# Masking half of the diagonal chunks of causal attention on GpSimd instead of TensorE

## The chip, the cores and the metric

The kernel runs on one core of one Trainium2 chip. A core has TensorE (PE, with its weight loads shown as PEld), VectorE (DVE), ScalarE (ACT), GpSimd (POOL) and SyncE (SP), each with its own queue of instructions, synchronised by semaphores. The metric is the device time of one execution in microseconds (us).

## The reference, cut to what matters

The input is 2 sequences of 1024 tokens of 128 features. The block is: half a mixture-of-experts feed-forward, causal attention with 16 heads of 64, half a feed-forward again, with layer norms between. The change touches only the mask:

```
scores = jnp.einsum('bhse,bhte->bhst', q, k)
causal = jnp.tril(jnp.ones((S, S), dtype=bool))
scores = jnp.where(causal, scores / jnp.sqrt(jnp.float32(E)), jnp.float32(-jnp.inf))
attn = jax.nn.softmax(scores, axis=-1)
out = jnp.einsum('bhst,bhte->bhse', attn, v)
```

## The kernel before, in words

The 2 x 16 heads are 32 heads for the kernel, and one *period* c of the attention loop does several things for several heads at once: the scores and exponentials of head c, the maxima of head c+2 (`S = q k` again, in coarse precision, reduced by DVE), the projection of q and k of head c+3, the values v of head c+1, and the product of probabilities and values of head c-1. Every second period also finishes the pair of heads c-3 and c-2: it transposes their outputs (L1306), copies the transposes to SBUF on ACT (`hpT`, L715) and multiplies by Wo (L1318).

A period is cut into 12 slots, one for each *chunk* of the transposed scores of head c. A chunk (`KCH`) is one block of 128 keys by up to 512 queries. Chunks 0 to 3 are 512, 384, 256 and 128 queries wide, 4 to 8 are 512 wide, and 9, 10 and 11 are 384, 256 and 128 wide. Chunks 0 to 3 and 8 to 11 begin on the diagonal (`DIAG`): their first 128 columns hold the triangle to be masked.

For chunk k the work goes through the engines so:

1. PE makes the scores in one of two PSUM banks, `S_BANK[k % 2]`: two matmuls of the chunk's width (L1263, L1264), and for a diagonal chunk a third, 128 columns wide, that adds a triangle of -1e30 (`identb` times `triT`, L1268). It waits for the exp of chunk k-2 (L1261).
2. ACT takes the exp into `p32[k % 6]`, f32 in SBUF (L695), then copies it to f16, `ph` (L705). In ACT's order the copy of chunk k-1 stands behind the exp of chunk k, and chunk 11's copy behind the next head's exp of chunk 0.
3. The rest `p32 - ph` goes to f16 as `pl`: on POOL (L559) for the eight chunks in `POOL_LO`, on DVE (L997) for chunks 0, 4, 6 and 10.
4. One period later PE multiplies `ph` and `pl` by the values (L1349 to L1351).

The order on each engine is written out by hand. On ACT the slots hold further work: `hh`, the high half of the projection (L667, slots 1 and 4), `mrows` (L710, slot 7), the two value copies `vh` and `v32` (L719, L723, slot 10), and in every second period `hpT` (L715, slots 1 and 3, behind the copy of the chunk before). On POOL a period is the eight subtractions in order of chunks, and then the low half of the values of the next head (L565). PE's two groups of transposes, in slots 1 and 3, write the same PSUM bank, so the second waits for `hpT` of the first (L1304).

Of the kernel before, what the change touches and what calls it, by code (L numbers as in the profile page):

```python
# [5 lines left out]
def macaron_block_kernel(nc, x, w1s, w1e, w2s, w2e, b1s, b1r, b2r, rw, rb, wq, wk, wv, wo, gamma, beta, out):  # L6
# [3 lines left out]
    ALU, ACT, AX = mybir.AluOpType, mybir.ActivationFunctionType, mybir.AxisListType  # L10

    P = 128
# [23 lines left out]
    KCH = [(j, P * j, 512 - P * j) for j in range(4)] + [(j, 512, 512) for j in range(4)] + \  # L36
          [(j, P * j, S - P * j) for j in range(4, QT)]
    NCH = len(KCH)
    POFF = [sum(c[2] for c in KCH[:k]) for k in range(NCH)]
    PW = sum(c[2] for c in KCH)  # L40
    KIDX = {(j, 0 if q0 < 512 else 1): k for k, (j, q0, n) in enumerate(KCH)}
    DIAG = [k for k, (j, q0, n) in enumerate(KCH) if q0 == P * j]
# [7 lines left out]
    assert len(QCH) == NCH and not any(by_width.values())  # L50
    BLOCKS = [(i, j) for i in range(QT) for j in range(i + 1)]
    BPS = len(BLOCKS) // NCH
    POOL_LO = [1, 2, 3, 5, 7, 8, 9, 11]
    MT_SLOT = 6
    PROJ_SLOTS = {0: 0, 3: 1}
# [34 lines left out]
    with ctx:  # L90
        def sb(name, shape, dt=f32):
            return ctx.enter_context(nc.sbuf_tensor(name, shape, dt))

        def sem(name):
            return ctx.enter_context(nc.semaphore(name))
# [79 lines left out]
        ph = [t[:, 0:PW] for t in probs]  # L175
        pl = [t[:, PW:2 * PW] for t in probs]
        NRING = 6
        p32 = [sb(f"p32_{i}", [P, 512]) for i in range(NRING)]
# [82 lines left out]
        ph_ready, pl_ready, pool_lo_ready = sem("ph_ready"), sem("pl_ready"), sem("pool_lo_ready")  # L261
        v32_ready, vl_ready = sem("v32_ready"), sem("vl_ready")
        aux_done, max_done, mhl_ready, mT_psum, mrows_ready, mrow_in = (sem(n) for n in
            ("aux_done", "max_done", "mhl_ready", "mT_psum", "mrows_ready", "mrow_in"))
        main_done, exp_done, pv_done, norm_done = (sem(n) for n in
            ("main_done", "exp_done", "pv_done", "norm_done"))
        hT_psum, hT_ready, wo_psum, y_ready = sem("hT_psum"), sem("hT_ready"), sem("wo_psum"), sem("y_ready")
        pool_step = sem("pool_step")

# [34 lines left out]
        def cnt(per, n, plus=0):  # L304
            return per * n + plus

        def wait_count(eng, s, v):

            if v > 0:
                eng.wait_ge(s, v)  # L310

        def pairs_to(n, per, plus=0):

            return per * (n // 2) + plus

        def wait_split(eng, c, k):

            while k < 0:
                c, k = c - 1, k + NCH
            if k in POOL_LO:  # L320
                wait_count(eng, pool_lo_ready, cnt(len(POOL_LO), c, POOL_LO.index(k) + 1))
            else:
                before = len([j for j in range(k) if j not in POOL_LO])
                wait_count(eng, pl_ready, cnt(NCH - len(POOL_LO), c, before + 1))

        def live(n):
            return 0 <= n < NHEADS

        def ends_pair(n):
            return live(n) and n % 2 == 1  # L330
# [3 lines left out]
        def projects(c):  # L334

            return live(c + 3) and c > EARLY[-1]
# [104 lines left out]
        def _(pool):  # L441
# [19 lines left out]
            for t in cum:  # L461
# [4 lines left out]
                                    pattern=[[1, P]], channel_multiplier=-1)  # L466
# [8 lines left out]
            for i in range(3):  # L475
                ins = nc.gpsimd.affine_select(out=chunk_of[:, :], in_=chunk_of[:, :], compare_op=ALU.not_equal,
                                              fill=W1_UP, base=-i * FC, pattern=[[-1, FC], [0, P]], channel_multiplier=1)
# [13 lines left out]
                                         pattern=[[-1, P]], channel_multiplier=1))  # L491
            link(nc.gpsimd.memset(triT[:, :], 0.0))
            link(nc.gpsimd.affine_select(out=triT[:, :], in_=triT[:, :], compare_op=ALU.is_ge, fill=NEG, base=0,
                                         pattern=[[1, P]], channel_multiplier=-1))
# [58 lines left out]
            def period(c):  # L553
                if live(c):

                    for k in POOL_LO:
                        n = KCH[k][2]
                        pool.wait_ge(ph_ready, cnt(NCH, c, k + 1))
                        nc.gpsimd.tensor_tensor(pl[c % 2][:, POFF[k]:POFF[k] + n], p32[k % NRING][:, 0:n],  # L559
                                                ph[c % 2][:, POFF[k]:POFF[k] + n],  # L560
                                                ALU.subtract).then_inc(pool_lo_ready, 1)
                if live(c + 1):

                    pool.wait_ge(v32_ready, cnt(1, c, 2))
                    nc.gpsimd.tensor_tensor(vl[(c + 1) % 4][:, :, :], v32[(c + 1) % 2][:, :, :],  # L565
                                            vh[(c + 1) % 4][:, :, 0:E], ALU.subtract).then_inc(vl_ready, 1)
# [16 lines left out]
        def _(act):  # L583
# [77 lines left out]
            def project_hi(c, g):  # L661

                act.wait_ge(proj_done, cnt(2, c, 6 + g + 1))
                if g == 0:

                    wait_count(act, stack_in, cnt(16 * 6, c, 2 * 16 * 6))
                nc.scalar.mul(hh[(c + 3) % 2][:, 512 * g:512 * g + 512], J_BANK[:, :],  # L667
                              1.0 / WA_UP).then_inc(hi_ready, 1)
# [17 lines left out]
            def period(c):  # L686
                for k in range(NCH):
                    if k - 1 in PROJ_SLOTS and projects(c):
                        project_hi(c, PROJ_SLOTS[k - 1])
                    if live(c):  # L690
                        j, q0, n = KCH[k]
                        act.wait_ge(main_done, cnt(NCH, c, k + 1))

                        wait_split(act, c, k - NRING)
                        nc.scalar.activation(p32[k % NRING][:, 0:n], S_BANK[k % 2][:, 0:n], ACT.Exp,  # L695
                                             scale=SCALE).then_inc(exp_done, 1)

                    k1, c1 = (k - 1) % NCH, c if k >= 1 else c - 1
                    if live(c1):
                        n = KCH[k1][2]  # L700
                        act.wait_ge(exp_done, cnt(NCH, c1, k1 + 1))
                        if k1 == 0:

                            wait_count(act, pv_done, cnt(2, c, -2))
                        nc.scalar.copy(ph[c1 % 2][:, POFF[k1]:POFF[k1] + n], p32[k1 % NRING][:, 0:n]).then_inc(ph_ready, 1)  # L705
                    if k == MT_SLOT + 1 and live(c + 1):

                        act.wait_ge(mT_psum, cnt(1, c, 2))
                        wait_count(act, mrow_in, cnt(16, c, 16))
                        nc.scalar.copy(mrows[:, :], J_BANK[:, :].bitcast(f16)[0:2 * QT, 0:P]).then_inc(mrows_ready, 1)  # L710
                    if k in T_SLOTS and ends_pair(c - 2):

                        q = T_SLOTS[k]
                        act.wait_ge(hT_psum, pairs_to(c - 2, 2, q + 1))
                        nc.scalar.copy(hpT[q][:, :], pair_banks(c, q)[0][:, :]).then_inc(hT_ready, 1)  # L715
                    if k == V_SLOT and live(c + 1):

                        act.wait_ge(v_psum, cnt(1, c, 2))
                        nc.scalar.mul(vh[(c + 1) % 4][:, :, 0:E], V_BANK[:, :].rearrange("p (t e) -> p t e", e=E),  # L719
                                      1.0 / WA_UP)  # L720

                        wait_count(act, vl_ready, cnt(1, c, 0))
                        nc.scalar.mul(v32[(c + 1) % 2][:, :, :], V_BANK[:, :].rearrange("p (t e) -> p t e", e=E),  # L723
                                      1.0 / WA_UP).then_inc(v32_ready, 1)
            for c in PERIODS:
                period(c)
            act.wait_ge(pl_ready, (NCH - len(POOL_LO)) * NHEADS)
            act.wait_ge(pool_lo_ready, len(POOL_LO) * NHEADS)
# [326 lines left out]
        def _(pe):  # L1055
# [194 lines left out]
            def period(c):  # L1250
                m = c - 1
                waited = set()
                for k in range(NCH):
                    if live(c):

                        j, q0, n = KCH[k]
                        b = c % 4
                        if k == 0:
                            pe.wait_ge(stack_in, cnt(16 * 6, c, 16 * 6))
                            pe.wait_ge(mrow_in, cnt(16, c, 16))  # L1260
                        wait_count(pe, exp_done, cnt(NCH, c, k - 1))  # L1261
                        dst, keys = S_BANK[k % 2][:, 0:n], slice(j * P, (j + 1) * P)
                        nc.tensor.matmul(dst, ks[b][:, keys], qs[b][:, q0:q0 + n], start=True, stop=False)  # L1263
                        last = nc.tensor.matmul(dst, km[b][:, keys], qm[b][:, q0:q0 + n], start=False,  # L1264
                                                stop=k not in DIAG)
                        if k in DIAG:

                            last = nc.tensor.matmul(S_BANK[k % 2][:, 0:P], identb[:, :], triT[:, :],  # L1268
                                                    start=False, stop=True)
                        last.then_inc(main_done, 1)  # L1270
                    if live(c + 2):

                        i, k0, n = QCH[k]
# [61 lines left out]
                    if live(m):  # L1335

                        for i, j in BLOCKS[BPS * k:BPS * (k + 1)]:
                            q = i // TB
# [60 lines left out]
```

## Time and profile before

| | |
|---|---|
| median of 3 executions | 876.08 us (875.7 to 878.91) |
| profiled execution | 876.16 us |
| its span | 874.3 us |
| busy PE, DVE, ACT, POOL | 750.3, 558.6, 518.6, 480.2 us |
| attention | about 240 to 672 us of the span |

The span is the time from the first to the last recorded instruction. Busy time is the time in which an engine has an instruction under way. A PE matmul's recorded length includes its way through the array; how long it holds the engine is seen from the start of the next one. In rows in order of time, the first number is the start, the second the length in us, and square brackets hold the idle time before it and who ended that.

### The profile page before, as it was taken

To read this page: it belongs to the slowest core of one execution; us is meant where nothing else is said; L and a number is where in the kernel's file an instruction comes from. 1 tells how busy PE (TensorE), PEld (TensorE's weight loads), DVE (VectorE), ACT (ScalarE), POOL (GpSimd) and SP (SyncE) were. 2 spreads that over 40 slices of the span, in tenths; PEclk is the share of its full clock that TensorE was granted. 3 is DMA by queue.
4 is the path that set the end of the run, shared out by engine and by line. 5 is a ranking of instruction groups with operands and counts; after the bars stand their busy time and mean duration, and the time that the engine had idled before them with its cause. 6 is when DMAs were issued, how large, how long until landed. Compare 5 with 4: busy or idle time off the path is not lost.

```text
span 874.3 us, 23830 instructions
## 1 busy us (share of the span) xinstructions
PE 750.3 (86%) x8852; PEld 554.5 (63%) x8852; DVE 558.6 (64%) x1466; ACT 518.6 (59%) x1178; POOL 480.2 (55%) x533
## 2 busy tenths in 40 slices
PE   1968999913699999999999999999998179899990
PEld 1737777712257777777777777777777156777770
DVE  5522444336688888888888888888875935233323
ACT  2340222223299989999899998999897333122222
POOL 5035777532056656566566656556565404477763
PEclk9987999965799999999999999999999559999995
DMA  6411111131331322313223131322300010111114
GB/s 217 129 50 62 47 53 53 38 108 25 85 74 42 72 62 51 74 39 75 52 61 74 39 74 42 72 63 51 74 3 3 6 42 1 32 52 53 54 44 153
DMA packets 35641, 52.46 MB, mean 60 GB/s; under 512 B 8460, under 2 KB 16908, under 8 KB 35532
## 3 DMA queue, kind: packets, MB, share of 16 engines
q1 hardware_dynamic: 30540, 40.71, 18.9%
q0 software_dynamic: 4992, 10.23, 3.7%
q8 instruction: 76, 1.25, 0.6%
q14 instruction: 33, 0.27, 0.1%
HBM read 17.33 MB, written 8.26 MB: 29 GB/s over the span
## 4 chain that ended last, share of the span: by engine, by line
PE 79%; DVE 7%; ACT 4%; DMA 3%; issue 3%; POOL 2%; SPq 1%; POOLq 0%; ACTq 0%; DVEq 0%
PE bank L1163 9%; PE bank L1279 7%; PE bank L1264 7%; PE bank L1263 7%; PE bank L1126 5%; PE bank L1349 4%; PE bank L1351 4%; PE bank L1350 4%; PE bank L1318 3%; PE bank L1150 3%; PE bank L1147 3%; PE bank L1114 3%; PE bank L1227 2%; PE bank L1152 2%; PE bank L1151 2%
## 5 line engine op out<-in xcount | busy, mean ns | idle before, releaser
L559 POOL TENSOR_TENSOR probs<-p,probs 128x512 f16<-128x512 f32 (+3 forms) x256 | 237.9, 943 | 161.3 <-ACT probs L705 161.1
L988 DVE TENSOR_REDUCE mpart<-bank 128x1 f32<-128x512 f32 (+3 forms) x384 | 208.1, 553 | 60.4 <-PE bank L1279 28.6
L695 ACT ACTIVATE p<-bank 128x512 f32<-128x512 f32 (+3 forms) x384 | 188.9, 492 | 21.9 <-PE bank L1264 10.0
L705 ACT CAST probs<-p 128x512 f16<-128x512 f32 (+3 forms) x384 | 195.4, 509 | 0.0
L1349 PE MATMUL bank<-vh,probs 128*128 128x65 f16 x1152 | 144.0, 195 | 0.3 <-POOL probs L559 0.3
L1350 PE MATMUL bank<-vls,probs 128*128 128x64 f16 x1152 | 143.9, 192 | 0.0
L1351 PE MATMUL bank<-vh,probs 128*128 128x65 f16 x1152 | 143.6, 193 | 0.0
L1279 PE MATMUL bank<-qsks 128*128 128x512 f16 (+3 forms) x384 | 126.6, 332 | 5.3 <-DVE mpart L988 4.0
L1263 PE MATMUL bank<-qsks 128*128 128x512 f16 (+3 forms) x384 | 125.4, 327 | 2.9 <-DMA qms<-mrows 1.5
L1264 PE MATMUL bank<-qms,km 66*128 66x512 f16 (+3 forms) x384 | 125.8, 328 | 0.0
L1349 PEld LDWEIGHTS bank<-vh,probs 128*128 128x128 f16 x1152 | 109.1, 97 | 18.6 <-POOL probs L559 0.5
L1350 PEld LDWEIGHTS bank<-vls,probs 128*128 128x128 f16 x1152 | 107.8, 99 | 15.4
L1351 PEld LDWEIGHTS bank<-vh,probs 128*128 128x128 f16 x1152 | 108.2, 97 | 0.0
L512 POOL DMA_INDIRECT ye<-v,dest x78 | 77.1, 988 | 46.5 <-DVE v L889 30.1
L997 DVE TENSOR_TENSOR probs<-p,probs 128x512 f16<-128x512 f32 (+1 forms) x128 | 88.7, 693 | 7.2 <-ACT probs L705 7.1
L630 ACT ACTIVATE p<-bank 128x512 f32<-128x512 f32 x40 | 23.9, 597 | 90.5 <-PE bank L1152 90.5
L630 ACT ACTIVATE qsks<-bank 128x512 f32<-128x512 f32 x38 | 22.7, 597 | 82.2 <-PE bank L1152 82.2
L1279 PEld LDWEIGHTS bank<-qsks 128*128 128x128 f16 x384 | 37.9, 99 | 45.1 <-DVE mpart L988 16.9
L880 DVE CAST v<-bank 128x128 f16<-128x128 f32 x78 | 22.7, 291 | 61.5 <-PE bank L1138 61.5
L889 DVE COPY v<-bank 128x128 f32<-128x128 f32 x78 | 22.7, 292 | 56.0 <-PE bank L1163 56.0
L1058 PE MATMUL bank<-identf,acc 128*128 128x128 f32 x48 | 12.1, 425 | 53.6 <-DVE acc L769 53.6
L1150 PE MATMUL bank<-v,w1h 128*128 128x128 f16 x312 | 57.1, 222 | 0.0
(194 smaller groups left out, 1839.1 us busy)
## 6 DMA issues: line engine op xcount, KB each, us to landing
qsks<-hh SPq DMA_DIRECT2D x96, 128.0 KB, 2.4
qms<-hh SPq DMA_DIRECT2D x32, 128.0 KB, 2.4
qsks<-ll SPq DMA_DIRECT2D x32, 128.0 KB, 2.4
km<-ll SPq DMA_DIRECT2D x32, 128.0 KB, 2.4
probs<-w1e SPq DMA_DIRECT2D x8, 256.0 KB, 6.0
xs<-acc SPq DMA_DIRECT2D x8, 256.0 KB, 2.4
w<-w2e SPq DMA_DIRECT2D x8, 256.0 KB, 4.4
hpair<-ye SPq DMA_DIRECT2D x4, 512.0 KB, 3.9
```

Source lines behind the costliest of these rows:

```text
L559: nc.gpsimd.tensor_tensor(pl[c % 2][:, POFF[k]:POFF[k] + n], p32[k % NRING][:, 0:n], ph[c % 2][:, POFF[k]:POFF[k] + n], ALU.subtract).then ...
L695: nc.scalar.activation(p32[k % NRING][:, 0:n], S_BANK[k % 2][:, 0:n], ACT.Exp, scale=SCALE).then_inc(exp_done, 1)
L705: nc.scalar.copy(ph[c1 % 2][:, POFF[k1]:POFF[k1] + n], p32[k1 % NRING][:, 0:n]).then_inc(ph_ready, 1)
L988: nc.vector.tensor_reduce(mpart[:, i, k0 // 512:k0 // 512 + 1], A_BANK[k % 2][:, 0:n], AX.X, ALU.max).then_inc(max_done, 1)
L997: nc.vector.tensor_tensor(pl[c2 % 2][:, POFF[k2]:POFF[k2] + n], p32[k2 % NRING][:, 0:n], ph[c2 % 2][:, POFF[k2]:POFF[k2] + n], ALU.subtrac ...
L1150: nc.tensor.matmul(h, w1h[:, w], high, start=False, stop=False)
L1263: nc.tensor.matmul(dst, ks[b][:, keys], qs[b][:, q0:q0 + n], start=True, stop=False)
L1264: last = nc.tensor.matmul(dst, km[b][:, keys], qm[b][:, q0:q0 + n], start=False, stop=k not in DIAG)
L1279: last = nc.tensor.matmul(A_BANK[k % 2][:, 0:n], qs[b][:, i * P:(i + 1) * P], ks[b][:, k0:k0 + n], start=True, stop=not diag)
L1349: nc.tensor.matmul(o, ph[m % 2][:, cols], vh[m % 4][:, j, :], start=(j == 0), stop=False)
L1350: nc.tensor.matmul(o[:, 0:E], ph[m % 2][:, cols], vl[m % 4][:, j, :], start=False, stop=False)
L1351: last = nc.tensor.matmul(o, pl[m % 2][:, cols], vh[m % 4][:, j, :], start=False, stop=(j == i))
```

## The change

Of the eight diagonal chunks, 0, 2, 8 and 10 (`SELECTED`) no longer get the third matmul. Their exp is taken of unmasked scores, and then POOL sets the part below the diagonal of the first 128 columns of `p32` to 0 in place (`affine_select`). ACT's copy to f16 of these chunks waits for this select by a new semaphore `mask_done`, where it waited for its own exp. In POOL's order the select of chunk k stands ahead of the subtraction of chunk k-1, and the select of chunk 0 behind everything of the period before. The other four diagonal chunks stay as they are.

```
+    SELECTED = [0, 2, 8, 10]
...
-                    for k in POOL_LO:
-                        n = KCH[k][2]
-                        pool.wait_ge(ph_ready, cnt(NCH, c, k + 1))
-                        nc.gpsimd.tensor_tensor(pl[c % 2][:, POFF[k]:POFF[k] + n], p32[k % NRING][:, 0:n],
-                                                ph[c % 2][:, POFF[k]:POFF[k] + n],
-                                                ALU.subtract).then_inc(pool_lo_ready, 1)
+                    for k in range(NCH + 1):
+                        if k in SELECTED:
+
+                            pool.wait_ge(exp_done, cnt(NCH, c, k + 1))
+                            pool.nop(nofuse=True)
+                            d = p32[k % NRING][:, 0:P]
+                            nc.gpsimd.affine_select(out=d, in_=d, compare_op=ALU.is_ge, fill=0.0, base=0,
+                                                    pattern=[[1, P]], channel_multiplier=-1).then_inc(mask_done, 1)
+                        if k - 1 in POOL_LO:
+
+                            n = KCH[k - 1][2]
+                            pool.wait_ge(ph_ready, cnt(NCH, c, k))
+                            nc.gpsimd.tensor_tensor(pl[c % 2][:, POFF[k - 1]:POFF[k - 1] + n], p32[(k - 1) % NRING][:, 0:n],
+                                                    ph[c % 2][:, POFF[k - 1]:POFF[k - 1] + n],
+                                                    ALU.subtract).then_inc(pool_lo_ready, 1)
...
-                        act.wait_ge(exp_done, cnt(NCH, c1, k1 + 1))
+                        if k1 in SELECTED:
+                            act.wait_ge(mask_done, cnt(len(SELECTED), c1, SELECTED.index(k1) + 1))
+                        else:
+                            act.wait_ge(exp_done, cnt(NCH, c1, k1 + 1))
...
-                                                stop=k not in DIAG)
-                        if k in DIAG:
+                                                stop=k not in DIAG or k in SELECTED)
+                        if k in DIAG and k not in SELECTED:
```

## Rows read from the trace of the kernel before

**Rows 1.** The page: busy time by engine, and the chain that ended last.
```profile
PE 750.3 (86%) x8852; PEld 554.5 (63%) x8852; DVE 558.6 (64%) x1466; ACT 518.6 (59%) x1178; POOL 480.2 (55%) x533
PE 79%; DVE 7%; ACT 4%; DMA 3%; issue 3%; POOL 2%; SPq 1%; POOLq 0%; ACTq 0%; DVEq 0%
```

**Rows 2.** Busy time by stretch: length, PE, PEld, DVE, ACT, POOL, clock, DMA.
```profile
260.00:640.00 380.00, 379.98 (x5618) 281.07 (x5616) 327.26 (x718) 349.22 (x832) 238.01 (x250) 1.00 0.27 59
240.00:260.00 20.00, 18.75 (x196) 10.68 (x195) 17.39 (x37) 19.18 (x47) 11.53 (x14) 1.00 0.30 66
640.00:660.00 20.00, 19.04 (x322) 14.75 (x320) 12.23 (x27) 18.64 (x46) 13.35 (x16) 1.00 0.01 2
```

**Rows 3.** Waits from 260 to 640: us in total, times, longest.
```profile
ACT hpT L715 <- PE bank L1306: 6.2, 13, 0.5
```

**Rows 4.** PE in order of time: chunk 0, chunk 6, second transposes.
```profile
402.03 0.22 PE L1268 MATMUL bank<-triT,identb 128*128 128x128 bf16 x1
...
402.09 0.38 PE L1279 MATMUL bank<-qsks 128*128 128x512 f16 x1
...
408.20 0.38 PE L1263 MATMUL bank<-qsks 128*128 128x512 f16 x1
...
418.95 0.60 PE L1306 MATMUL bank<-identf,hpair 128*128 128x128 f32 x4
```

**Rows 5.** POOL by line and shape: busy us, mean ns, idle before.
```profile
L451 POOL TENSOR_SCALAR_AFFINE_SELECT identf<-identf 128x128 f32<-128x128 f32 x1 | 0.3, 285 | 0.2 <-POOL identf L450 0.2
```

**Rows 6.** POOL in order of time, over one pair of heads.
```profile
403.27 0.66 POOL L559 TENSOR_TENSOR probs<-p,probs 128x128 f16<-128x128 f32 x1 [0.94 <-ACT probs L705]
403.88 1.12 POOL L565 TENSOR_TENSOR vls<-v,vh 128x512 f16<-128x512 f32 x1
405.62 1.99 POOL L559 TENSOR_TENSOR probs<-p,probs 128x384 f16<-128x384 f32 x2 [0.62 <-ACT probs L705]
407.85 0.43 POOL L559 TENSOR_TENSOR probs<-p,probs 128x128 f16<-128x128 f32 x1 [0.24 <-ACT probs L705]
...
412.25 3.22 POOL L559 TENSOR_TENSOR probs<-p,probs 128x512 f16<-128x512 f32 x3 [0.68 <-ACT probs L705]
```

**Rows 7.** ACT in order of time, over the same pair.
```profile
402.38 0.62 ACT L695 ACTIVATE p<-bank 128x512 f32<-128x512 f32 x1
402.87 0.32 ACT L705 CAST probs<-p 128x128 f16<-128x128 f32 x1
...
404.25 0.61 ACT L705 CAST probs<-p 128x512 f16<-128x512 f32 x1
...
405.60 0.41 ACT L705 CAST probs<-p 128x256 f16<-128x256 f32 x1
...
406.99 0.60 ACT L695 ACTIVATE p<-bank 128x512 f32<-128x512 f32 x1
...
407.91 0.60 ACT L695 ACTIVATE p<-bank 128x512 f32<-128x512 f32 x1
...
414.77 0.39 ACT L705 CAST probs<-p 128x256 f16<-128x256 f32 x1
415.07 0.58 ACT L695 ACTIVATE p<-bank 128x512 f32<-128x512 f32 x1
415.56 0.28 ACT L705 CAST probs<-p 128x128 f16<-128x128 f32 x1
...
416.86 0.61 ACT L705 CAST probs<-p 128x512 f16<-128x512 f32 x1
417.37 0.59 ACT L715 COPY hpT<-bank 128x512 f32<-128x512 f32 x1
...
429.99 0.62 ACT L695 ACTIVATE p<-bank 128x512 f32<-128x512 f32 x1
```

**Rows 8.** DVE in order of time: two subtractions of equal width.
```profile
405.82 1.26 DVE L997 TENSOR_TENSOR probs<-p,probs 128x512 f16<-128x512 f32 x1
...
409.87 0.68 DVE L997 TENSOR_TENSOR probs<-p,probs 128x512 f16<-128x512 f32 x1
```

More of the change, by code:

```diff
@@ L264, in macaron_block_kernel @@
             ("aux_done", "max_done", "mhl_ready", "mT_psum", "mrows_ready", "mrow_in"))
-        main_done, exp_done, pv_done, norm_done = (sem(n) for n in
-            ("main_done", "exp_done", "pv_done", "norm_done"))
+        main_done, exp_done, mask_done, pv_done, norm_done = (sem(n) for n in
+            ("main_done", "exp_done", "mask_done", "pv_done", "norm_done"))
         hT_psum, hT_ready, wo_psum, y_ready = sem("hT_psum"), sem("hT_ready"), sem("wo_psum"), sem("y_ready")
```

## The prediction, on record before the result

> **What bounds the kernel now.** I read the page's totals and chain first: PE is busy 86% of the span and 79% of the chain that ended last is PE [rows 1]. The table by stretches then shows where: from 260 to 640 us PE is busy 379.98 of 380 us at clock 1.00, while ACT is busy 349.22 and POOL only 238.01 [rows 2]. That stretch is the steady part of attention. The exp of chunk 0 of one head starts at 402.38 and that of the head two later at 429.99 [rows 7], so a pair of heads takes 27.61 us, 13.8 a head, and 380 us are 13.8 pairs. ACT has 30.8 us idle in them, 1.12 us a head: it runs close behind PE. In the list of waits of that stretch ACT waits for PE, most plainly at the copy of the transposed heads: 13 times, 6.2 us [rows 3]. Only in the last heads (640 to 680) and the first (240 to 260) is PE not full, and there ACT is the fullest engine (18.64 and 19.18 of 20) [rows 2]. I then read ACT, POOL and PE in order of time over one pair, because the change adds a wait from ACT to POOL and what counts is what stands in POOL's queue.
>
> **What goes.** Four 128-column matmuls a head, 128 in all. Their records say 0.22 us, but that is latency: L1268 starts at 402.03 and the next matmul at 402.09 [rows 4], so each holds PE 0.055 us (0.06 as printed). That is 0.22 us a head and 7.0 us in all, wherever PE sets the pace.
>
> **What is added on POOL.** 128 selects of 128x128 f32. The trace has one such select, 0.285 us, on an otherwise quiet core. It is that of `identf` [rows 5]. POOL's 128-wide subtraction beside other work takes 0.43 to 0.66 [rows 6]. The price of a select thus lies between 0.285 and 0.66; I take 0.285 to 0.35, since it is the same instruction with one input. Work on POOL grows by 1.1 to 2.6 us a head from 8.7 (238.01 over 27.5 heads) out of 13.8, so its total doesn't bind. Its place does: ACT's copy of a selected chunk now waits for POOL.
>
> **The wait, select by select.** ACT's order is exp(k), copy(k-1), exp(k+1), copy(k), so a select has about one copy and one exp, 0.5 to 1 us, before it is missed. From ACT's end to POOL's start a hand-over takes 0.08 (copy of chunk 11 ends at 403.19, POOL starts at 403.27 [rows 6, 7]); I take as much for the way back.
> - Chunk 0 is the bad one. In POOL's order its select stands behind the last subtraction of the previous head (chunk 11), which needs ACT's copy 11, and behind the 512-wide one of the values (L565, 1.12). They run at 403.27 and 403.88 and end at 405.00 [rows 6]. The select then ends at 405.29 and copy 0 starts at 405.37, where it now starts at 404.25 [rows 7]: ACT is 1.12 us late. Queued behind that copy are exp 2, copy 1, and in every second head ACT's transposed-head copy (hpT, L715).
> - Chunk 2 and 8: POOL is between subtractions; hidden.
> - Chunk 10: where the second head of a pair follows (415.07), chunks 7, 8 and 9 (512, 512 and 384 wide) run in one go, 3.22 from 412.25 [rows 6]. The first two take 1024/1408 of it and end at 414.6; the select ends at 414.9 and copy 10 could start at 414.97. It starts at 414.77 now [rows 7], so this costs 0.2 us there, wherever ACT is by then, since both shift together.
>
> **What becomes of the lateness.** First head of a pair: late by 1.12 after copy 0. ACT's present waits for PE then absorb some: copy 2 starts at 405.60 and exp 5 at 407.91, and the four steps between (copy 2, hh, exp 4, copy 3) need 0.30, 0.50, 0.50 and 0.20 (spacings where ACT runs gapless: 414.77 to 415.07 for a copy of 256, 415.07 to 415.56 for a 512, 0.20 an estimate from 0.28 to 0.32 less the overlap of 0.1) [rows 7]. That is 2.31 for 1.50: 0.81 absorbed. 0.31 is left. PE needs exp 4 only at 408.20 [rows 4], when it now has it since 407.59, so PE goes on. From there to 414.77 ACT runs without a gap, and chunk 10 adds 0.2: late by 0.51 at copy 11 of the second head.
> Second head: copy 11 to copy 0 is now 1.30 (415.56 to 416.86). With the wait it is 0.32 + 0.08 + the subtraction 0.43 to 0.66 + 1.12 + 0.285 + 0.08, which is 2.3 to 2.55. ACT is 1.5 to 1.75 late at copy 0, and hpT comes right behind: it ended at 417.96 [rows 7]. PE may not start the second transposes (L1306, now 418.95) into the same bank before that, a margin of 0.99. PE would be 0.33 earlier by the six matmuls removed up to there; of the margin 0.92 counts after the hand-over. So PE is stalled until 0.6 to 0.85 us later than its present start. The two removals after that give back 0.11: a pair is 0.5 to 0.75 us longer by the shortest select. The 13 waits for these transposes in 13.8 pairs [rows 3] say that this knot is in every pair.
> One more term comes from a resource both use. DVE's 512-wide subtraction takes 1.26 at 405.82, begun while POOL subtracts (405.62, two in 1.99), and 0.68 at 409.87 [rows 6, 8]; POOL's 128-wide one takes 0.66 where DVE subtracts too, else 0.43. In the first head DVE's subtraction of chunk 0 would start just after the delayed copy 0, at 406.1, and hold up select 2 (ready 406.43) until 406.8: copy 2 would start 0.3 later, between 0 and 0.6. I add 0.2, and take 0.8 us a pair, 11.0 us over 13.8 pairs.
> The Trainium skill, "SBUF — State Buffer", section "Who interferes with whom", says that a DVE instruction with two SBUF inputs and a GpSimd instruction that reads SBUF exclude each other, and that the one issued first holds the interface to its end. Taken in full it would make the pair 0.1 us longer than my 0.8; as independent engines it would be 0.6. The rows of 1.26 beside 0.68 agree with it.
>
> **The ends.** In heads 30 and 31 there is no projection between copy 11 and copy 0, ACT is the bound, and the same chain costs 2.3 against 0.6 (1.30 less hh), 1.7 a head; the first two heads, ACT-bound too, 1.1 and 0.2 or so. Less what ACT idles there, 4.5 us in all, between 2.5 and 6.
>
> **Sum.** 876.16 (the profiled execution; the median is 876.08, so no correction) + 11.0 + 4.5 = 891.7 us. The feed-forward stages, before 230 and after 680 us, are untouched.
>
> **Rivals.**
> - Hidden after all: 869 us, 10%. ACT's idle 1.12 us a head is just the 1.12 that the select of chunk 0 costs; if POOL's subtraction and L565 come sooner, or PE's margin at the transposes is wider than read, PE never waits and keeps the 7.0 us. It needs a lateness at hpT below 0.9 us, where the rows add to 1.5. Against it: the order of POOL's queue, which no speed changes.
> - Balance: 876 us, from 872 to 880, 14%. PE waits at the transposes but only some 0.3 a pair, which just eats the removals, and the ends cost under 4.
> - A dear select: 907 us, 10%. If each costs 0.66 like the subtraction beside a busy DVE, the three on the path (chunk 0 twice, chunk 10) add 0.37 each: 1.1 a pair, 15 us. For it: DVE is busy 86% of the stretch. Against: most of that is reduction from PSUM, beside which POOL's 128-wide one still took 0.43. A drop of PE's clock through the new gaps belongs here; PE busy 18.75 of 20 kept 1.00 [rows 2], so I give it little.
> - My forecast, ACT late behind select 0 and PE caught at the transposes: 66%, its own range 883 to 900.
>
> Faster by over 0.5% (under 871.7; about what a measurement of this kernel can tell from no change) 0.10; within 0.5% 0.14; slower 0.76. The range 875 to 904 leaves out most of the first rival, part of the second and the dear end.
>
> **What would show it.** ACT idle before L705 released by POOL's select, over 1 us, once a head, and next to none for chunks 2 and 8; L565 directly ahead of the select in POOL's order; PE idle before L1306 released by ACT's hpT, about 0.6 us in every second head; DVE and POOL no fuller than before plus the selects; pairs 28.2 to 28.8 us long instead of 27.61. I am wrong if PE is still full in the steady stretch, or if the waits sit at chunks 2 and 8.

## The result, and the profile after

The changed kernel takes 887.26 us (median of 4 executions, 885.12 to 891.28) against 876.24 for the kernel before (its median with one execution more): the ratio is 1.0125, 95% interval 1.0082 to 1.0168. A later comparison gave 1.0138 (1.0107 to 1.0169). So it is slower by 11 to 12 us; forecast were 15.5. The profiled execution took 885.12 us, 8.96 more than the profiled one of before, with a span of 883.3 us; where the other 2 us are is said below, under the sum. Lines have moved: the exp is L705, ACT's copy to f16 L718, `hpT` L728, POOL's select L563, its subtraction L569, the values' subtraction L575, the transposes L1319.

The page of the changed kernel, its busy times and its chain; they answer to [rows 1]:

```profile
PE 748.8 (85%) x8724; PEld 548.5 (62%) x8724; DVE 553.1 (63%) x1466; ACT 515.7 (58%) x1178; POOL 504.0 (57%) x661
PE 44%; POOL 17%; ACT 13%; issue 11%; DVE 8%; DMA 4%; SPq 2%; POOLq 0%; ACTq 0%; DVEq 0%
```

POOL has 128 instructions more and TensorE 128 fewer, and no engine is much fuller: POOL's selects are busy 46.4 us, but its subtractions of `p32 - ph` take 18 less than before (219.9 for 237.9), so that POOL is busy only 23.8 more. But the chain has changed hands: PE was 79% of it and is 44%, POOL and ACT went from 6% to 30%. Then the stretches and waits (columns as in [rows 2, 3]):

```profile
260.00:640.00 380.00, 375.40 (x5456) 273.79 (x5454) 318.55 (x713) 342.36 (x824) 254.61 (x358) 1.00 0.27 59
640.00:660.00 20.00, 16.80 (x264) 12.83 (x260) 12.48 (x28) 15.87 (x40) 13.13 (x20) 1.00 0.01 3
```
```profile
ACT probs L718 <- POOL p L563: 26.3, 27, 1.0
PEld bank L1319 <- ACT hpT L728: 9.3, 13, 0.8
```

The first view shows the steady stretch in its first row: PE, full before, has gaps of 4.6 us. The second (260 to 640 us) names them: ACT waits 27 times for POOL's select, once a head and 0.97 us on average, and PE's second transposes wait 13 times for `hpT`, once a pair and 0.72 us each. In order of time, at the head boundary where it happens, ACT and then POOL (they answer to [rows 7] from 415.07 and [rows 6]):

```profile
527.56 0.59 ACT L705 ACTIVATE p<-bank 128x512 f32<-128x512 f32 x1
528.05 0.29 ACT L718 CAST probs<-p 128x128 f16<-128x128 f32 x1
528.24 0.60 ACT L677 ACTIVATE hh<-bank 128x512 f16<-128x512 f32 x1
528.72 0.49 ACT L705 ACTIVATE p<-bank 128x384 f32<-128x384 f32 x1
530.19 0.62 ACT L718 CAST probs<-p 128x512 f16<-128x512 f32 x1 [0.98 <-POOL p L563]
530.71 0.58 ACT L728 COPY hpT<-bank 128x512 f32<-128x512 f32 x1
```
```profile
528.41 0.43 POOL L569 TENSOR_TENSOR probs<-p,probs 128x128 f16<-128x128 f32 x1 [0.32 <-ACT probs L718]
528.80 1.11 POOL L575 TENSOR_TENSOR vls<-v,vh 128x512 f16<-128x512 f32 x1
529.87 0.28 POOL L563 TENSOR_SCALAR_AFFINE_SELECT p<-p 128x128 f32<-128x128 f32 x1
```

The exp of chunk 0 is done at 528.15. Its select is 0.28 long and starts at 529.87, because POOL has first to wait for copy 11 (528.34), and then does 0.43 (the last subtraction of the head before) and 1.11 (the values). Copy 0 waits from 529.21 to 530.19, `hpT` stands right behind it, and PE behind `hpT`:

```profile
531.35 0.66 PE L1319 MATMUL bank<-identf,hpair 128*128 128x128 f32 x4 [0.34 <-ACT hpT L728]
```

A pair of heads takes 27.83 us (exp 0 at 499.73 and 527.56; 27.84 in most pairs) where it took 27.61.

### The profile page after: what moved, and what is told of

Same layout as the page of the kernel before. It is cut to its first block, busy times and chain, and to the rows that moved or that the text cites. A ratio compares the mean times of both kernels' runs of the same rounds, so it can differ in the third digit from the quotient of the medians.

```text
span 883.3 us, 23830 instructions
## 1 busy us (share of the span) xinstructions
PE 748.8 (85%) x8724; PEld 548.5 (62%) x8724; DVE 553.1 (63%) x1466; ACT 515.7 (58%) x1178; POOL 504.0 (57%) x661
## 4 chain that ended last, share of the span: by engine, by line
PE 44%; POOL 17%; ACT 13%; issue 11%; DVE 8%; DMA 4%; SPq 2%; POOLq 0%; ACTq 0%; DVEq 0%
POOL probs L569 10%; PE bank L1176 9%; ACT p L705 6%; PE bank L1139 4%; POOL p L563 3%; POOL vls L575 3%; PE bank L1163 3%; ACT probs L718 3%; PE bank L1160 3%; PE bank L1127 2%; PE bank L1165 2%; PE bank L1164 2%; DMA km<-ll 2%; PE bank L1292 2%; PE bank L1277 2%
## 5 line engine op out<-in xcount | busy, mean ns | idle before, releaser
L569 POOL TENSOR_TENSOR probs<-p,probs 128x512 f16<-128x512 f32 (+3 forms) x256 | 219.9, 867 | 87.6 <-ACT probs L718 84.5
L718 ACT CAST probs<-p 128x512 f16<-128x512 f32 (+3 forms) x384 | 196.7, 512 | 33.3 <-POOL p L563 32.5
L705 ACT ACTIVATE p<-bank 128x512 f32<-128x512 f32 (+3 forms) x384 | 189.2, 493 | 13.7 <-PE bank L1277 7.4
L1010 DVE TENSOR_TENSOR probs<-p,probs 128x512 f16<-128x512 f32 (+1 forms) x128 | 82.1, 642 | 17.6 <-ACT probs L718 16.5
L563 POOL TENSOR_SCALAR_AFFINE_SELECT p<-p 128x128 f32<-128x128 f32 x128 | 46.4, 363 | 61.0 <-ACT p L705 61.0
```

What stands on the lines that cost most here:

```text
L569: nc.gpsimd.tensor_tensor(pl[c % 2][:, POFF[k - 1]:POFF[k - 1] + n], p32[(k - 1) % NRING][:, 0:n], ph[c % 2][:, POFF[k - 1]:POFF[k - 1] + ...
L1010: nc.vector.tensor_tensor(pl[c2 % 2][:, POFF[k2]:POFF[k2] + n], p32[k2 % NRING][:, 0:n], ph[c2 % 2][:, POFF[k2]:POFF[k2] + n], ALU.subtrac ...
```

## The experiments

All but the re-run are the changed kernel with one edit (two in the run with eight selects). "Pair" is the spacing of equal instructions two heads apart in the steady stretch. "Attention" is the time from its first exp to its last in the profiled execution: 430.31 us before (240.35 to 670.66), 441.14 in the changed kernel (238.60 to 679.74). Ratios are to the kernel before, on the same chip and in the same session; they are not quotients of two medians and can differ from them by 0.2%. "Saved" and "lost" are worked out from the ratios.

### TensorE's part alone

```
-                        if k in SELECTED:      (the select on POOL)
...
-                            act.wait_ge(mask_done, ...)
+                        act.wait_ge(exp_done, cnt(NCH, c1, k1 + 1))
```

> Chunks 0, 2, 8 and 10 are masked by nobody (that part of the mask is left out): no triangle matmul, no select, ACT's copy waits for its own exp as before. This is TensorE's part of the change alone. My theory (four 128-column matmuls a head are worth 0.055 us each and PE sets the pace): 876.2 - 7.0 = 869.2 us, pair of heads 27.17 instead of 27.61. Rival (ACT, 1.1 us a head behind, is the real pace-maker and the removal is worth little): 874 to 876 us.

Measured: ratio 0.9949 (0.9925 to 0.9974), 871.58 us, 4.5 us saved, pair 27.22. The pair gives 0.39 us for eight matmuls, 0.049 each; 0.44 was expected. The removal is worth something, and nearly all of what the spacing of matmul starts said. The 4.5 us (2.3 to 6.6 by the interval) are below the 7.0 forecast, and the time alone lies between the theory's 869.2 and the rival's 874 to 876; the pair decides against the rival. The steady pairs give 0.39 x 13.8 = 5.4 us, and attention takes 424.40, 5.9 less than before, so the ACT-bound ends give next to nothing. This kernel leaves out part of the mask.

### The wait's part alone

```
-                                                stop=k not in DIAG or k in SELECTED)
-                        if k in DIAG and k not in SELECTED:
+                                                stop=k not in DIAG)
+                        if k in DIAG:
```

> All selects and waits as in the changed kernel, but the triangle matmuls stay on all eight chunks (masked twice): the wait's part alone. My theory (PE is stalled at the second transposes until ACT's hpT is out, wherever it came from): of the four matmuls put back, those ahead of that wait only fill it, so the pair is 27.84 + 0.1, the time 888 to 890 us. Rival (the two parts simply add): 887.3 + 7.0 = 894 us.

Measured: 1.0184 (1.0144 to 1.0223), 893.14 us, 16.1 us lost: a miss. The steady pair is 27.95, within 0.01 of what my theory said. The time is not: it is nearly the rival's, and in time the two parts do add (16.1 lost here less 4.5 saved above is 11.6, and the change costs 11 to 12). What is added to the changed kernel lies mostly outside the regular pairs: single heads of 14.85, 15.28 and 14.50 us where 14.21 is regular (below), 2.0 together; a first interval between two `mrows` copies of 14.90 where the changed kernel had 13.93; and 1.2 more in the last heads. The granted clock is 0.91 in 240 to 260 (1.00 in the changed kernel) and 0.85 in 660 to 680 (0.91 in the changed kernel, 1.00 in the one before). Why the triangle matmuls bring these irregular heads and clock drops, no run takes apart.

### Which select?

```
-    SELECTED = [0, 2, 8, 10]
+    SELECTED = [2, 8, 10]
```

> SELECTED = [2, 8, 10]: only chunk 0 goes back to the triangle in PSUM. My theory (the select of chunk 0 alone makes the stall, the other three are hidden): three matmuls a head saved, 96 x 0.055 = 5.3 us, 871 us; ACT idle before the copy next to nothing. Rival (every select that ACT waits for costs its share of the loss of some 18 us): 876.2 - 5.3 + 13.5 = 884 us.

Measured: 0.9965 (0.9942 to 0.9988), 873.84 us, 3.1 us saved, pair 27.34. Of ACT's waits in the steady stretch:

```profile
ACT probs L718 <- POOL p L563: 3.7, 13, 0.3
```

Taking one select of four back turns a loss of 11 to 12 us into a gain of about two thirds of what TensorE's part gives (3.1 us of 4.5; by the pair 0.27 of 0.39, with three matmuls of four removed). The rival falls. The idle time of ACT that is left was expected to be next to nothing; it stands at copy 2, 0.28 to 0.30 once a pair, where the select now takes 0.70 beside DVE's subtraction. The pair is what the matmuls alone give (27.61 - 6 x 0.049 = 27.32), so TensorE does not feel it.

### One instruction moved in POOL's queue

```
+                        if k == 0:
+                            pool.wait_ge(v32_ready, cnt(1, c, 1))
+                            nc.gpsimd.tensor_tensor(vl[c % 4][:, :, :], v32[c % 2][:, :, :],
+                                                    vh[c % 4][:, :, 0:E], ALU.subtract).then_inc(vl_ready, 1)
                         if k - 1 in POOL_LO:
...
-                if live(c + 1):      (the same instruction at the end of the period)
```

> The changed kernel with one instruction moved in POOL's order: the subtraction of the next head's values (L575, 1.12 us) stands behind the select of chunk 0 instead of ahead of it. My theory (place in POOL's queue): copy 11 to copy 0 then needs 0.29 + 0.08 + 0.43 to 0.65 + 0.28 + 0.04, 1.1 to 1.35 us, against 1.28 to 1.38 that pass anyway; the stall is gone and the 7.0 us of TensorE are kept: 869 to 870 us. Rival (the selects cost through POOL's load and the interface shared with DVE, whatever their place): 876 us or more.

Measured: 0.9977 (0.9956 to 0.9998), 874.94 us, pair 27.24. All four selects stand and the loss is gone: some 13 us between this and the changed kernel, for the order of two instructions. The steady part is as forecast, and within 0.02 of the pair with no select at all, which speaks against the rival there. The time is 4 to 6 us above the forecast and within 2 us of the rival's "876 or more"; by the time alone they are not told apart. The missing gain is in the ends: attention takes 428.26, 3.9 more than without selects. The third head takes 13.25 where it took 12.36 without selects, and the last two intervals between `mrows` copies 25.54 together for 23.83. There ACT is the bound, and it still waits 0.39 at copy 0.

### The place, not the length

```
-                            d = p32[k % NRING][:, 0:P]
+                            d = p32[k % NRING][:, 0:8]
```

> As the changed kernel, but each select covers 8 columns instead of 128 (so most of the triangle of these chunks stays unmasked): place and waits the same, length not. My theory (the stall is made by the 0.43 + 1.12 that stand ahead of the select): the select shrinks from 0.28 to 0.1 or 0.15, ACT's stall at copy 0 from 0.98 to 0.8, the pair from 27.84 to 27.5: 882 to 885 us. Rival (the length of the select itself is what costs): the stall is mostly gone, 870 to 873 us.

Measured: 1.0057 (1.0035 to 1.0079), 881.97 us, pair 27.47. This kernel too leaves out part of the mask. From the list of this line's instructions:

```profile
L563 POOL TENSOR_SCALAR_AFFINE_SELECT p<-p x128: 183/193/716, 241.1 to 677.9; 128x8 f32<-128x8 f32 x128
```

Eight columns still take 0.19 us (median) against 0.29 for 128, and ACT's stall is 0.90 instead of 0.98. The rival (the length is what costs) had the stall mostly gone and 870 to 873 us, so the place makes most of the stall. But the length is not nothing: it is on the chain three times before PE is caught, in select 0 and select 2 of a pair's first head (0.36 for 0.46) and select 0 of its second, 0.1 us each. Copy 0 of a pair's second head comes 15.35 us after the pair's exp 0 instead of 15.70, and the pair is 0.36 shorter: what the chain loses is what the pair loses, and more than half of the loss in time is gone.

### The copy that TensorE waits for, ahead of the late one

```
+                    if k == 1 and ends_pair(c - 2):      (hpT of the first transposes)
+                        ...
                     k1, c1 = (k - 1) % NCH, c if k >= 1 else c - 1
                     if live(c1):                         (copy of chunk k-1)
```

> As the changed kernel, but in ACT's order the copy of the first transposes (hpT, slot 1) stands ahead of copy 0, so it runs inside the stall. My theory (TensorE loses its time at the second transposes, waiting for hpT behind the late copy 0): the wait of L1319's line is gone, the pair falls from 27.84 to 27.2 to 27.4, the time to 880 to 882 us; the first and last heads keep their loss. Rival (TensorE would be caught anyway, at the score banks that wait for exp): pair stays at 27.8, 887 us.

Measured: 1.0055 (1.0034 to 1.0076), 880.86 us, regular pair 27.27, and no wait of the transposes is left among those of the steady stretch, whose longest entries are now:

```profile
POOL probs L569 <- ACT probs L724: 73.4, 83, 2.2
...
ACT probs L724 <- POOL p L563: 19.1, 25, 1.0
```

ACT still stalls once a head, and PE no longer waits for it. So it is this knot through which the stall reached TensorE in the steady part. The pair is 0.33 shorter than before the change, and yet attention is 4.8 us longer (435.07): the ends and irregular heads cost some 9 us. In the steady part the trace has `mrows` intervals of 13.65 us and six of 13.86 to 14.34 in their place.

### An intermediate place, and a new wait

```
+                        if k == NCH and live(c + 1):      (the values, ahead of chunk 11's)
+                            pool.wait_ge(v32_ready, cnt(1, c, 2))
+                            nc.gpsimd.tensor_tensor(vl[(c + 1) % 4][:, :, :], ...
```

> The changed kernel with the values' subtraction one place earlier in POOL's order: ahead of chunk 11's subtraction, so that it can start while POOL waits for copy 11. Both still stand ahead of select 0. My theory (the stall is what POOL still has to do after copy 11): by the rows of the changed kernel the stall at copy 0 falls from 0.98 to 0.2 in one head of a pair and to 0.65 in the other, which is under TensorE's margin at the second transposes: pair 27.2 to 27.3, 873 to 876 us. Rival (what counts is how much stands ahead of the select in POOL's order): 887 us as before the move.

Measured: 1.0094 (1.0064 to 1.0124), 886.36 us, pair 27.71: a miss, and the number is the rival's 887. The stalls of ACT did shrink, which the rival did not say, to 0.28 in one head; but 0.82, not 0.65, in the other, and another wait appeared. PE's waits from 260 to 640 us, then DVE and POOL in order of time:

```profile
PEld bank L1243 <- DVE ll L965: 12.3, 27, 0.5
...
PEld bank L1322 <- ACT hpT L731: 2.9, 13, 0.2
```
```profile
503.79 0.50 DVE L1013 TENSOR_TENSOR probs<-p,probs 128x256 f16<-128x256 f32 x1
504.20 1.10 DVE L1020 TENSOR_SCALAR mhl<-negm 128x8 f16<-128x8 f32 x1
505.21 0.68 DVE L1004 TENSOR_REDUCE mpart<-bank 128x1 f32<-128x512 f32 x1
505.81 0.68 DVE L965 SCALAR_TENSOR_TENSOR ll<-bank,hh 128x512 f16<-128x512 f32 x1
```
```profile
503.95 1.32 POOL L567 TENSOR_TENSOR vls<-v,vh 128x512 f16<-128x512 f32 x1
```

An instruction of DVE on 8 columns takes 1.10 us: it ends at 505.30, when POOL's values do (505.27). In the changed kernel it stands at another moment:

```profile
500.47 0.16 DVE L1017 TENSOR_SCALAR mhl<-negm 128x8 f16<-128x8 f32 x1
```

Behind it wait the reduction and `ll`, and for `ll` waits PE's projection (L1243), once a head. In the other head of the pair it is DVE's subtraction that is long while POOL does its values:

```profile
518.97 0.78 DVE L1013 TENSOR_TENSOR probs<-p,probs 128x256 f16<-128x256 f32 x1
```

The theory that only POOL's work after copy 11 counts holds roughly for ACT's stall, but the steady pair is set by something it left out: DVE instructions that take longer beside POOL's. That this is what costs TensorE the pair is read from these rows; no run took it apart. Nor is it most of the loss: attention is 9.7 us longer than before (439.96), and of this the steady pairs give 1.4, the heads up to the fifth 2.7, and the last heads, where the stalls are still 1.03 to 1.30, 5.6.

### Other chunks

> SELECTED = [2, 3, 8, 10]: four matmuls saved as in the change, but chunk 3 takes the place of chunk 0. Its copy stands behind hh or hpT in ACT's order, which gives POOL 1.7 us. My theory (a select is free where POOL reaches it in time): pair 27.22 as with no select at all, next to no idle on ACT, 872 to 873 us, faster than the kernel before. Rival (four selects a head load POOL and the shared interface): 876 us.

Measured: 0.9967 (0.9952 to 0.9983), 874.16 us, pair 27.28, 1 to 2 us above the forecast. ACT's idle time is not nothing, and it is again that of copy 2:

```profile
ACT probs L718 <- POOL p L563: 3.9, 14, 0.3
```

> SELECTED = [2, 3, 8, 10, 11]: five matmuls saved. The select of chunk 11 stands behind chunk 9's subtraction and pushes back chunk 11's, in one head of two by 0.2 us. My theory: pair 27.12, 871 to 872 us. Rival (chunk 11 is on the chain to the next head's values and gives a stall as chunk 0 did): pair 27.5, 878 us.

Measured: 0.9969 (0.9953 to 0.9985), 874.96 us, pair 27.17. The pair is near the theory's 27.12, the time 3 us above its 871 to 872. Both are 0.3% faster than the kernel before; the fifth select shortens the pair again by 0.11 but not the time. In the traces the 1.5 us that the pairs give over the run before it are lost in the last heads, which take 1.3 longer (from the third last `mrows` copy to the last exp).

> All eight diagonal chunks by the select, none by the triangle, and the values' subtraction behind the select of chunk 0. My theory (a select is free as long as POOL reaches it within one copy and one exp): another 0.39 us a pair from TensorE, pair 26.8 to 27.0, but POOL now has selects for chunks 9 and 11 behind 512- and 384-wide subtractions, 0.1 to 0.3 us of stall each, and the first and last heads lose: 870 to 874 us. Rival (the ACT queue, now the bound, pays for every wait): pair 27.4 or more, 880 us.

Measured: 1.0018 (0.9999 to 1.0037), 878.20 us, pair 27.16: a miss by 4 us in time, and in the pair too (26.8 to 27.0 expected). Two things are edited here, the list of selects and the place of the values. With eight selects ACT waits for POOL 59 times in the steady stretch, and `hpT` is late again:

```profile
ACT probs L717 <- POOL p L563: 21.1, 59, 0.5
PEld bank L1318 <- ACT hpT L727: 5.3, 14, 1.0
```

The second four matmuls a head bring 0.06 to 0.08 a pair where the first four brought 0.39.

### The changed kernel once more

> The changed kernel once more, beside more runs of the kernel before. If the 11 us are of the mechanism that the first trace shows (3.2 in the steady pairs, the rest in the first and the last heads), the ratio stays near 1.0125 and the profile again has pairs of 27.84 us. If part of it was an unlucky draw of the clock, it comes down to some 1.007.

Measured: 887.68 us, ratio 1.0138 (1.0107 to 1.0169), regular pairs of 27.84 again, attention 440.90. So the loss is no draw of one session. Two intervals are clearly irregular, one head of 14.86 for 14.21 and a pair of 28.11. The first shows what it is. SyncE's DMA issues in the head before it, and the wait in PE that follows:

```profile
271.42 0.47 SPq L418 DMA_DIRECT2D qsks<-hh  x1
...
273.21 2.03 SPq L421 DMA_DIRECT2D qsks<-hh  x1
275.28 0.60 SPq L423 DMA_DIRECT2D qsks<-ll  x1
275.92 0.60 SPq L424 DMA_DIRECT2D km<-ll  x1
```
```profile
PEld bank L1276 <- DMA km<-ll: 0.7, 1, 0.7
```

One issue takes 2.03 us instead of 0.6. In the trace of before eight such issues took 0.96 to 1.98 and PE waited for none of them. These DMAs start after `hh` and `ll` of slot 4, which the stall of ACT has pushed back, and must have landed when the next period begins. The other traces fit: each has 4 to 9 slow issues (over 0.9 us) between 245 and 640 us, and PE has waits for these DMAs there in the seven traces with a late copy 0 or eight selects (2 to 7 waits, 0.5 to 3.3 us), and none in the six others. That lateness is what turns a slow issue into a wait of TensorE is argued from this; no run took it apart.

## Why the prediction was right, and where its sizes were off

**The place of the loss was right.** Once a head, over a copy of chunk 0, with POOL's values directly ahead of the select; PE caught at the second transposes, in every pair; nothing at chunks 2 and 8. The experiments bear this out from four sides: without select 0 a gain, with the values behind the select a gain, with `hpT` moved the knot gone, with selects of 0.19 us the stall still there at 0.90.

**TensorE's part** was put at 0.44 us a pair and is 0.39.

**The steady pair** was forecast 0.8 longer and is 0.22 to 0.23, so the pairs of 28.2 to 28.8 us that the prediction named as its sign did not come. Counting in us from a pair's exp 0 (at 402.38 before, at 514.49 after), by the starts in order of time:

| | before | after | late | forecast |
|---|---|---|---|---|
| copy 0, first head | 1.87 | 2.89 | 1.02 | 1.12 |
| exp 5 | 5.53 | 5.89 | 0.36 | 0.31, and 0.2 for the interface |
| copy 10 | 12.39 | 12.76 | 0.37 | 0.2 more |
| copy 0, second head | 14.48 | 15.70 | 1.22 | 1.5 to 1.75, and 0.2 |
| second transposes | 16.57 | 16.86 | 0.29 | 0.6 to 0.85, and 0.2 |

The absorption in the first head was right: 0.82 (1.02 late at copy 0, 0.16 more at copy 2 by the interface, 0.36 left at exp 5) for 0.81. Three terms were too large. First, the step from copy 11 to copy 0: 2.14 us in the second head (528.05 to 530.19), 0.84 more than before, where I had 2.3 to 2.55, 1.0 to 1.25 more. The hand-over back to ACT is 0.04 and not 0.08 (select 529.87 + 0.28, copy at 530.19), POOL's instructions overlap by 0.04 (528.41 + 0.43 against 528.80), and chunk 11's subtraction took the low end, 0.43. By the same two the first head's copy 0 was 1.02 late and not 1.12. Second, chunk 10: the 0.2 were 0.01, since its select ends just when ACT comes to copy 10 (527.25):

```profile
526.93 0.28 POOL L563 TENSOR_SCALAR_AFFINE_SELECT p<-p 128x128 f32<-128x128 f32 x1
```

Third, a little, the interface: 0.16 in the first head (select 2 took 0.46 and copy 2 came 0.16 late) for 0.2. A margin of 0.93 at the transposes agrees with the 0.92 of the forecast; so every hundredth by which the lateness was over-priced went straight into the pair, and 1.22 instead of 1.7 to 1.95 left a third of the stall. Over 13.8 pairs that is 3.2 us for 11.0. The rival "balance" (PE late by some 0.3 a pair) has the lateness at the transposes, 0.29, almost exactly; it fell because the removals behind them do not pay it back (27.84 for 27.61) and because of the ends.

**The ends** were put at 4.5 us and cost 7.7. In the profiled execution of after, from the `mrows` copy at 634.74 (before: 631.78) to the last exp at 679.74 (670.66) it is 45.00 us against 38.88, 6.1 more. There the stall of ACT is three times 1.46 to 1.47, in the last three heads and not in two:

```profile
641.56 0.62 ACT L718 CAST probs<-p 128x512 f16<-128x512 f32 x1 [1.47 <-POOL p L563]
656.36 0.62 ACT L718 CAST probs<-p 128x512 f16<-128x512 f32 x1 [1.46 <-POOL p L563]
668.69 0.62 ACT L718 CAST probs<-p 128x512 f16<-128x512 f32 x1 [1.47 <-POOL p L563]
```

These are 4.4 us; besides, ACT waits 2.95 for PE there where it waited 1.59. The first heads, from the first exp 0 to the fifth, take 53.17 for 51.60, 1.6 more (forecast 1.3). Another part I had put aside as unlikely, and it came: after PE was busy 2.39 of 5 us the clock fell.

```profile
665.00:670.00 5.00, 2.39 (x41) 1.92 (x38) 1.51 (x3) 3.53 (x11) 3.34 (x6) 1.00 0.02 3
670.00:675.00 5.00, 5.00 (x46) 3.79 (x46) 1.17 (x4) 3.33 (x9) 2.25 (x4) 0.66 0.00 2
```

Before, both stretches (665 to 675) have clock 1.00 with PE busy 5.00 and 3.93. At 0.66, two thirds of those 5 us were at the lower level of 1.2 GHz. ACT waits there and just behind for matmuls three times, 1.85 us in all. The re-run has such a drop too, at another place (0.69 in 660 to 665, after PE was busy 3.76 of 5 us); what sets the place is open.

**The sum.** Attention is 10.8 us longer (441.14 for 430.31): 3.1 in the steady part, 1.6 in the first heads, 6.1 in the last. In the re-run it is 10.6 longer, and the medians differ by 11.0 and 10.8, so attention holds the whole loss. The profiled executions differ by only 8.96 because in the one of after attention began 1.75 us earlier (first exp at 238.60 for 240.35), at the end of a stretch that the edit does not touch. So the forecast of 891.7 came near in part by luck: the steady part over three times too dear (11.0 for 3.2), the ends too cheap (4.5 for 7.7), and the two errors cancel in part.

**The rule on the shared interface** of the Trainium skill ("SBUF — State Buffer", section "Who interferes with whom") was cited for 0.1 us a pair. Here selects took 0.28 to 0.66, the long ones beside a DVE subtraction: chunk 2's 0.46 in one head of two, chunk 8's mostly 0.38 and 0.66. In this the trace agrees with the rule, and I used it for chunk 2 alone. DVE's 8-column instruction, 0.16 to 1.10, has one input and is not covered by what I cited.

**The rivals.** "Hidden after all" fell with PE's 13 waits at the transposes and with the time, "balance" as said above. "A dear select" fell too: the selects of chunk 0 took 0.28 to 0.30, and only those of chunk 2 and 8, which have room, met the busy interface. They have less room than I thought: in the runs where copy 0 is on time (only 2, 8 and 10; the values moved; chunk 3 for 0) chunk 2's select took 0.69 to 0.78 in one head of two and held ACT 0.28 to 0.36 once a pair, which PE did not feel.

## What to carry to other kernels

When an engine that is close behind the bound is made to wait for a third one, price what stands in that third engine's queue ahead of the new instruction, and the instruction itself only with it: here 0.28 us of work, 32 times, cost 11 us, and one instruction moved turned that into a gain of 2 us. Choose the places where the waiting engine has other work first (chunks 2, 3, 8 and 10, not 0). And count the ends of a pipeline and the margins of its DMAs as terms of their own: the steady pairs, 0.8% longer, were less than a third of this loss.

## What the runs showed of the hardware

- An affine select of GpSimd on f32 in SBUF takes 0.29 us (median) on 128x128 and 0.19 on 128x8, so most of it does not depend on the columns; beside a DVE subtraction of two SBUF operands the 128-column one took up to 0.66 in the changed kernel and 0.82 in the run with the values one place earlier.
- A tensor_scalar of DVE on 8 columns took 1.10 us when it fell beside a 512-wide subtraction of POOL, 0.40 beside a 128-wide one (515.66 in the changed kernel), 0.16 in most other heads, and DVE's reductions from PSUM that lie beside the same POOL work kept their 0.68 to 0.69.
- From the end of a POOL instruction to the start of ACT's that waits for it: 0.03 us (0.04 by the rounded rows above); from ACT's to POOL's: 0.08 (median), up to 0.14.
- A 128-column matmul in a full stream is worth 0.049 us (0.39 us for eight, in the pair without selects).
- The granted clock of TensorE fell to its lower level once inside attention in the changed kernel, at 670 us, after PE was busy 2.39 of 5 us; in the kernel before PE kept 1.00 there.
- Of the DMA issues of SyncE in attention most took 0.60 us and 4 to 9 of each trace 0.9 to 2.2.
